# A decoder layer on one core: the second batch's attention up to C moved into the first batch's front, and later steps moved to new places

**Trace summary.** One profiled execution on the slowest core, in us unless ns is written; L12 is line 12 of the kernel. 1 busy time (PEld: TensorE's weight loads), 2 busy tenths in 40 slices (PEclk: granted clock), 3 DMA queues, 4 the chain that ended last, 5 costly groups with the idle time before them and its releaser, 6 DMA issues.

```text
span 218.1 us, 3893 instructions
## 1 busy us (share of the span) xinstructions
PE 175.1 (80%) x1284; PEld 122.8 (56%) x1284; DVE 145.8 (67%) x509; ACT 139.0 (64%) x261; POOL 81.6 (37%) x87
## 2 busy tenths in 40 slices
PE   7879998493696676778788969979999999999700
PEld 7659883170021010131341669969999999998600
DVE  2778738649999999998997478775533434474004
ACT  2150175982899999999898597393556656656200
POOL 2386500001200000221750122847788557688600
PEclk9999999969559889679658999999999999999955
DMA  4497999900000000000118199321459997445441
GB/s 128 148 277 225 299 288 284 241 17 0 0 2 3 0 0 0 0 0 5 49 49 231 78 389 374 45 24 38 149 107 353 364 287 192 52 45 80 37 144 48
DMA packets 33249, 27.56 MB, mean 126 GB/s; under 512 B 2239, under 2 KB 31165, under 8 KB 33229
## 3 DMA queue, kind: packets, MB, share of 16 engines
q1 hardware_dynamic: 27933, 24.06, 35.9%
q0 software_dynamic: 4720, 2.99, 10.1%
q10 hardware_dynamic: 576, 0.26, 0.5%
HBM read 10.41 MB, written 7.71 MB: 83 GB/s over the span
## 4 chain that ended last, share of the span: by engine, by line
PE 40%; DVE 35%; ACT 9%; DMA 6%; issue 4%; POOL 4%; POOLq 1%; SPq 0%; ACTq 0%; DVEq 0%
DVE ring L1083 12%; PE bank L838 9%; PE bank L848 9%; PE bank L689 6%; PE bank L753 5%; PE bank L859 5%; DVE ring L1080 5%; DMA total<-shared 3%; POOL total L511 3%; DVE stats L974 3%; ACT L643 2%; DMA hrow<-total 2%; DMA shared<-in_x_dram 2%; ACT ring L599 2%; PE bank L740 1%
## 5 line engine op out<-in xcount | busy, mean ns | idle before, releaser
L599 ACT ACTIVATE ring<-ring 128x1536 f32<-128x1536 f32 (+1 forms) x38 | 58.0, 1533 | 11.1 <-DVE ring L1083 8.7
L753 PE MATMUL bank<-ring,w_pad 128*32 128x512 f32 x308 | 50.5, 745 | 17.3 <-ACT ring L599 17.2
L511 POOL DMA_INDIRECT total<-shared x28 | 44.0, 1573 | 20.3 <-ACT shared L654 7.7
L1083 DVE TENSOR_SCALAR ring<-FT,txtT 128x512 f32<-128x512 f32 x104 | 43.1, 478 | 3.1 <-ACT FT L582 3.0
L442 POOL TENSOR_TENSOR rstd<-var_eps,minus_half 128x4 f32<-128x4 f32 x7 | 7.6, 1080 | 71.4 <-DVE var_eps L979 71.4
L753 PEld LDWEIGHTS bank<-ring,w_pad 128*32 128x32 f32 x308 | 8.1, 120 | 46.5 <-ACT ring L599 39.1
L1265 DVE COPY hT<-bank 128x128 f32<-128x128 f32 x30 | 8.7, 289 | 26.7 <-PE bank L689 26.4
L593 ACT ACTIVATE ring<-FT,txtT 128x512 f32<-128x512 f32 x35 | 24.7, 710 | 0.0
L499 POOL DMA_INDIRECT sent<-hrow,slot x16 | 15.6, 977 | 15.9 <-DVE slot L1194 11.6
L689 PE MATMUL bank<-ident 128*128 128x128 f32 x136 | 18.0, 299 | 1.5 <-POOL ident L434 1.5
L689 PEld LDWEIGHTS bank<-ident 128*128 128x128 f32 x136 | 17.5, 156 | 2.0 <-POOL ident L434 1.5
(11 more groups left out here) (202 smaller groups left out, 271.8 us busy)
## 6 DMA issues: line engine op xcount, KB each, us to landing
ring<-wall SPq DMA_DIRECT2D x14, 640.0 KB, 4.6
wall<-in_L_ffn_w_dram SPq DMA_DIRECT2D x24, 128.0 KB, 3.6
wall<-in_L_ffn_wg_dram SPq DMA_DIRECT2D x8, 256.0 KB, 3.8
sent<-pad_row SPq DMA_DIRECT2D x2, 975.0 KB, 8.8
total<-pad_row SPq DMA_DIRECT2D x5, 320.0 KB, 5.5
shared<-sent SPq DMA_DIRECT2D x2, 780.0 KB, 5.4
hrow<-total SPq DMA_DIRECT2D x4, 256.0 KB, 3.8
shared<-in_x_dram SPq DMA_DIRECT2D x2, 256.0 KB, 3.1
```

Source lines behind the costliest of these rows:

```text
L511: nc.gpsimd.indirect_dma_start(out=total[b][side], out_offset=bass.IndirectOffsetOnAxis(ap=hs[:, b, i, TOK:TOK + 1].bitcast(U32), axis=0), ...
L599: last = nc.scalar.activation(ring[:, slot, 0:n - by_act, :], ring[:, slot, 0:n - by_act, :], ACT.Tanh)
L753: mm = nc.tensor.matmul(bank[7][q * QW:(q + 1) * QW, :], w_pad[:, QW - 1 - row:2 * QW - 1 - row], ring[:, slot, i, :], start=(row == 0), s ...
L1083: ins = nc.vector.tensor_scalar(ring[:, slot, i, :], FT[:, b, :], txtT[:, b * T + t0 + i:b * T + t0 + i + 1], None, ALU.add)
```

**Old kernel.**

| | us |
|---|---|
| median of three runs | 219.57 |
| profiled execution, its own time | 219.87 |
| its span in the trace | 218.1 |

**Reference program.**

```python
def reference(x, ctx, mask, ...):
    x = x + attn(layernorm(x))       # linear attention, then a layernorm of its own
    x = x + xattn(layernorm(x), ctx) # additive cross-attention
    x = x + ffn(layernorm(x))        # top 2 of 8 experts

def attn(h):
    q, k, v = h @ Wq, h @ Wk, h @ Wv
    q = softmax(q, over features) * D ** -0.5
    k = softmax(k, over tokens)
    out = (q @ (k.T @ v)) @ Wo + bo
    return layernorm(h + out) * gamma + beta

def xattn(f, txt):
    # the large part: tanh of 512 x 77 x 128 per batch
    hid = tanh((txt @ Ws)[:, None, :, :] + (f @ W)[:, :, None, :] + b)
    att = softmax(hid @ w + mask, over the text)
    th = att @ txt
    return tanh(th @ Wcw) * f + tanh(th @ Wcb)
```

**Change tried.** The attention of batch 1 up to C (h0T, k, q, both exponentials, kE, AT, C and the copies of them) is issued in the front, between the steps of batch 0, on TensorE in place of a part of the dummy transposes. Batch 1's h0T and kE are now copied by ScalarE. The constants of the routing are copied before the groups too. The steps of batch 1 from the output on, and the steps of the end of batch 0, stand at other groups; other groups leave all rows to VectorE, and the groups whose rows are added from PSUM start two groups earlier.

```diff
         def rows_by_act(g):
-            return 0 if g >= GROUPS + 10 and not from_psum(g) else BY_ACT
+            return 0 if g in (GROUPS - 4, GROUPS - 3, 2 * GROUPS - 3, 2 * GROUPS - 2) else BY_ACT
         def from_psum(g):
-            return GROUPS + 13 <= g < GROUPS + 18
+            return GROUPS + 11 <= g < GROUPS + 16
...
-        attention_pe = {0: ["kq"], 3: ["kE"], 4: ["AT", "qE", "C"], 5: [5], 9: [8], 10: [9]}
-        attention_dve = {(2, 1): [1], (3, 0): ["k"], (3, 1): ["q"], (6, 0): ["kE"], (6, 2): ["r"], (7, 0): ["AT"],
-                         (7, 1): ["qE", "C"], (8, 0): [5], (9, 2): [6], (10, 0): [7], (11, 2): [8], (12, 1): ["h1T"],
-                         (14, 1): [9]}
+        attention_pe = {0: [5], 11: [8], 13: [9]}
+        attention_dve = {(6, 2): [5], (9, 1): [6], (12, 1): [7], (14, 0): [8], (15, 1): ["h1T"], (18, 0): [9]}
         N0 = GROUPS
-        end_pe = {N0 + 5: [6, 7], N0 + 7: [9], N0 + 11: [10], N0 + 12: [11, 12]}
+        end_pe = {N0 + 5: [6, 7], N0 + 7: [9], N0 + 14: [10], N0 + 15: [11], N0 + 16: [12]}
...
-        end_dve = {(N0 + 7, 0): [0], (N0 + 7, 2): ["max"], (N0 + 8, 1): [2, "sums"], (N0 + 9, 0): [4, "stats"],
-                   (N0 + 10, 1): [5], (N0 + 11, 0): [6], (N0 + 12, 0): [7, "used"], (N0 + 12, 2): [9, 8, "slots"],
-                   (N0 + 13, 0): ["we", "owner"], (N0 + 14, 0): [10], (N0 + 15, 2): [11], (N0 + 17, 1): [12]}
+        end_dve = {(N0 + 7, 0): [0], (N0 + 7, 2): ["max"], (N0 + 8, 2): [2, "sums"], (N0 + 9, 0): [4, "stats"],
+                   (N0 + 10, 0): [5], (N0 + 10, 1): [6], (N0 + 10, 2): [7, "used"], (N0 + 11, 0): [9, 8, "slots"],
+                   (N0 + 16, 0): ["we"], (N0 + 16, 1): ["owner"], (N0 + 18, 0): [10], (N0 + 19, 0): [11], (N0 + 19, 2): [12]}
...
 # ScalarE
-            for stage in range(STAGES):
+            for stage in (1, 2, "qexp", 3):
+                attention(0, stage)
+            for stage in (1, 2, "kE", "qexp"):
+                attention(1, stage)
+            for stage in (8, 9):
                 attention(0, stage)
...
             for g in range(GROUPS):
-                if g == 4:
-                    attention(1, 2)
                 tanh_group(g)
...
 # TensorE
             attention(0, 5)
+            attention(1, 1)
...
-            keep_clock(66)
+            keep_clock(4)
+            attention(1, "kq")
+            keep_clock(14)
+            attention(1, "kE")
+            keep_clock(6)
+            attention(1, "AT")
+            keep_clock(6)
             attention(0, 8)
             keep_clock(6)
             attention(0, 9)
-            keep_clock(36)
+            attention(1, "C")
+            attention(1, "qE")
+            keep_clock(20)
             pe.wait_ge(v["txt"], 1)
-            attention(1, 1)
...
 # VectorE, in the front (its loop over the stages of batch 0)
                 if stage == "C":
                     attention(1, 0)
+                if stage == 5:
+                    attention(1, "k")
+                if stage == 7:
+                    attention(1, "q")
...
-                if stage == 7:
+                if stage == 8:
+                    attention(1, "AT")
+                    attention(1, "r")
                     # copies of w_pad, cwcb and txtT, as before
...
+                    route_constants()
+                    attention(1, "C")
+                    attention(1, "qE")
...
             for g in range(1, GROUPS):
-                for i in range(GROUP - BY_ACT):
+                for i in range(GROUP - rows_by_act(g)):
                     for stage in attention_dve.get((g, i), []):
                         attention(1, stage)
-                    if (g, i) == (15, 0):
-                        route_constants()
                     add_row(g, i)
-            dve.wait_ge(v["txt"], 2)
+            dve.wait_ge(copied["FT"], 2)
```

More of the change, by code:

```diff
@@ L255, in decoder_layer_program @@
         v = {n: sem("v_" + n) for n in (
-            "cols", "WvT", "WvWo", "txt", "h0", "neg_kmax", "neg_qmax", "kE", "AT", "C", "h1", "added",
+            "cols", "WvT", "WvWo", "txt", "h0", "neg_kmax", "neg_qmax", "AT", "C", "h1", "added",
             "centred", "mask", "rhoT", "exp_in", "wsbs_pre", "x2", "h2", "h2T", "dtop", "probs", "used", "slot", "owner",
             "over_cols", "z", "hT", "we", "weT", "start", "match", "rows", "att", "first")}
-        copied = {n: sem("copied_" + n) for n in ("h0T", "qET", "h1T", "FT")}
+        copied = {n: sem("copied_" + n) for n in ("h0T", "kE", "qET", "h1T", "FT")}
         a = {n: sem("a_" + n) for n in (
@@ L558, in attention @@
                 A, Q, K, M = attention_banks[b]
-                if stage == 1 and b == 0:
+                if stage == 1:
                     act.wait_ge(t["h0T"], b + 1)
@@ L566, in attention @@
                                          accum_out=ksum[:, b:b + 1]).then_inc(a["kexp"], 1)
+                if stage == "kE":
+                    act.wait_ge(t["kE"], b + 1)
+                    nc.scalar.copy(kE[:].rearrange("p c d -> p (c d)"), A[:, :]).then_inc(copied["kE"], 1)
+                if stage == "qexp":
                     act.wait_ge(v["neg_qmax"], b + 1)
@@ L716, in attention @@
                 if stage == "AT":
-                    pe.wait_ge(v["kE"], b + 1)
+                    pe.wait_ge(copied["kE"], b + 1)
                     for c in range(C):
@@ L861, in tile_down, with keep_clock @@
                 mm.then_inc(t["y"], 1)
-            def keep_clock(n):
+            def keep_clock(n, free=bank[1]):
                 for _ in range(n):
-                    transposed(bank[5][:, 0:P], ident[:], P)
+                    transposed(free[:, 0:P], ident[:], P)
             pe.wait_ge(ident_ready, 1)
-            keep_clock(28)
+            keep_clock(28, bank[5])
             pe.wait_ge(attn_w_in, 64)
@@ L1005, in attention @@
                         norm_apply(("in", b), xs, h0[:, b], v["h0"], moments_in1, rstd_in1)
-                if stage == 1 and b > 0:
-                    dve.wait_ge(t["h0T"], b + 1)
-                    nc.vector.tensor_copy(h0T[:, :], A[:, :]).then_inc(copied["h0T"], 1)
                 if stage == "k":
@@ L1019, in attention @@
                     nc.vector.tensor_copy(kE[:].rearrange("p c d -> p (c d)"), A[:, :])\
-                        .then_inc(v["kE"], 1)
+                        .then_inc(copied["kE"], 1)
                 if stage == "qE" and b > 0:
```

**Outcome.** New time over old: 0.9557, so faster.

The kernel takes 210.41 us (median of 10 runs, 207.91 to 215.04) against 219.75 us before: 9.3 us less by the medians. The ratio is 0.9557, with a 95% interval from 0.9489 to 0.9625, which is 9.7 us less. Some executions of every kernel are slower than the rest; the medians hold all of them, and the ratios leave out those more than about 1.5% above the fastest. The forecast was 211 us, in a range from 207.5 to 215.5 us.

What follows compares the result with a forecast made beforehand. From 29 to 121 us ScalarE and VectorE together were taken to bound the kernel. VectorE's gain of 11 us, less 1.5 us and 1 us of costs, gave 8.5 us off 219.57 us: 211 us, range 207.5 to 215.5 us.

Steps and rivals of the forecast that it cites:

- The fourth wait becomes empty, since its input is ready long before.: Tanh stretch: VectorE's last of four waits for TensorE's second-batch attention steps, 1.21 us, was to vanish though its step stays there.
- VectorE gains some 11 us.: Tanh stretch, 29 to 121 us: VectorE sheds attention waits, about 3.5 us of copies and maxima, and 0.4 us for one row.
- So VectorE sets the gain.: Tanh stretch: ScalarE alone could give up 13.2 us (11.0 waits, 2.15 exponentials), so VectorE's some 11 us limits the gain.
- Another 1 us for new waits where the ring is full or TensorE is at a lower clock.: Allowance of 1 us, subtracted from the gain, for new waits at a full ring or a lower TensorE clock.
- 1.5 us in the front.: Cost: key maximum before first batch's x1, about 0.5 us; VectorE's copies of constants, C and q before second group, about 1.
- The feared chain: Front: ScalarE holds first batch's h1T and FT behind second's kE copy and exponentials, 1 to 2 us per link; about 218 us.
- The load of the sorted rows does not hold the experts, whose length stays.: After the tanh: first batch's slots come earlier by more than the stretch shrinks, so the experts are not delayed, length unchanged.
- The total of 8.5 us: Whole kernel: predicted net gain, 11 - 1.5 - 1 = 8.5 us off 219.57 us.

**Why the prediction was right.**

**The main cause.** The gain comes mainly from VectorE no longer standing before TensorE's attention steps of the second batch while it should add rows. Before, it stood for 7.7 us in six waits between 30 and 50 us, ScalarE waited 11.0 us for its rows over the whole stretch, 8.2 us of it in the first batch, and from 50 us on VectorE was full and could not make up the loss. With the attention up to C made in the front and TensorE's step to the attention's output behind group 0, these waits are gone, and ScalarE comes to the second batch at 68.01 us instead of 78.67 us. The forecast named this cause. Three kernels show it. With 7.2 us of waits put back into the changed kernel, and no work, it took 217.18 us: 7.3 us more by the ratios against one measurement of the changed kernel and 5.4 us against the other, and ScalarE came to the second batch 6.8 us later. With the attention moved alone, and a single wait of 4.58 us left, the kernel took 213.36 us. With that wait taken away too, and the end of the first batch and the split of rows at their old places, it took 208.66 us.

**The rivals.** The new places of the first batch's end and the new split of rows alone have a ratio of 0.9989. Together with the moved attention nothing of the gain needs them: without them the ratio is 0.9495, with them 0.9557 and 0.9644 in two measurements; whether they cost a little stays open, since the intervals overlap. Nor is TensorE's clock the gain: at one mean granted clock, 0.902, executions of before took 220.53 and 221.41 us and executions of after 214.01 and 214.70 us, some 6.6 us less; at 0.931 before took 219.82 to 220.97 us, and at 0.934 one execution of after took 209.19 us, some 11 us less.

**"The fourth wait becomes empty, since its input is ready long before."** This was VectorE's wait of 1.21 us for the attention's output. Right in the outcome, wrong in the reason. A ready input is not enough: TensorE's step must also stand early enough among its own. Left behind group 5, that step held VectorE for 4.58 us, longer than the 1.21 us of before, because VectorE came earlier. Setting it behind group 0, as the change does, took 4.2 us off by the ratios.

**"VectorE gains some 11 us."** The forecast added 6.9 us of waits, 3.5 us of VectorE's copies and maxima and a row of 0.4 us. The waits were sized well. The work was not: put back into the changed kernel without waits, 3.7 us of VectorE's work and 2.15 us of ScalarE's exponentials made ScalarE come to the second batch 2.7 us later, and nearly all of that is the exponentials. VectorE's work, which the sum counted in full, was worth some 0.6 us; ScalarE's exponentials, which the sum left out, were paid in full. The two errors nearly cancel, so that the sum came out close is in this part luck.

**"So VectorE sets the gain."** The forecast took the smaller of two sums, 11 us for VectorE and 13.2 us for ScalarE. VectorE sets it only in the second half. In an execution of the changed kernel that took 209.19 us ScalarE works without a gap from 40 to 70 us (10.00 of 10 us busy in each 10 us). In the rows of the second batch VectorE is behind again and ScalarE waits: it comes to them 10.7 us earlier, its last tanh ends 10.2 us earlier (110.8 for 121.0 us), so 0.5 us is given back.

**"Another 1 us for new waits where the ring is full or TensorE is at a lower clock."** The full ring did not come: no wait for a free place in the ring stands in VectorE's list. The lower clock did. VectorE waits at the first batch's routing, 0.76 us ahead of the logits and 0.90 us ahead of the tile counts (`tiles_k`), and ScalarE then stands 1.8 us behind it. The second of these waits goes with TensorE's clock. The two lines of each kernel, TensorE's scores ahead of the counts and VectorE's step on them, first in the execution of 209.19 us, then in the kernel with the waits back:

```profile
83.97 3.19 PE L757 MATMUL bank<-ring,w_pad 128*32 128x512 f32 x16
...
87.42 0.18 DVE L1182 TENSOR_TENSOR tiles_k<-bank,full_f 128x24 f32<-128x24 f32 x1 [0.90 <-PE bank L788]
```

```profile
90.91 1.92 PE L757 MATMUL bank<-ring,w_pad 128*32 128x512 f32 x16
...
93.44 0.18 DVE L1182 TENSOR_TENSOR tiles_k<-bank,full_f 128x24 f32<-128x24 f32 x1
```

The granted clock was 0.72 from 82 to 88 us in the first and 1.00 from 89 to 95 us in the second, where the wait is gone and ScalarE stands 0.9 us instead of 1.8 us. The wait for the logits is the same in both.

**"1.5 us in the front."** This was the price of the key maximum (0.5 us) and of the copies ahead of the second group (1 us). In the execution of 214.01 us it cost 0.7 us: FT starts 0.2 us later (28.48 for 28.29 us), and VectorE's first row 0.7 us later (29.74 for 29.08 us); in the execution of 209.19 us it was 0.9 us (29.93 us). Most of the added work lies in the shadow of waits that were there before. The feared chain, ScalarE holding FT behind the second batch's exponentials, did not come: its last exponential ends at 26.1 us, and TensorE's h1T releases the next copy at 26.68 us.

**"The load of the sorted rows does not hold the experts, whose length stays."** Right: in the execution of 214.01 us the slots are ready at 91.2 us instead of 101.7 us, and the load is issued at 103.42 us instead of 113.92 us. From the first copy of an expert's sum to the end of the span it is 94.7 us (112.60 to 207.3 us, in the execution of 209.19 us) and was 95.1 us (122.97 to 218.1 us).

The total of 8.5 us lies between the two measurements: 9.7 us and 7.8 us by the ratios. Errors of its terms that are smaller than that spread cannot be told from the times.

**What to carry to other kernels.**

Where two engines share a pipeline through a ring, look in the timeline of the one that feeds it for short waits inside its order, and for the stretch after which it is full: what it loses ahead of that stretch is mostly paid at the end (7.2 us of waits cost 5.4 to 7.3 us here). A wait for a step that stands behind a recent group of the reader costs the more, since it lasts until the lead in the ring is gone. A step strewn among such work must stand early enough in the order of the engine that makes it, too: when only the one that waits came earlier, its wait grew from 1.21 to 4.58 us. Work of the feeding engine is cheaper there as long as it has a lead (3.7 us cost some 0.6 us); work of the engine that is full is paid in full.

**What the runs showed of the hardware.**

TensorE's clock falls and rises within the stretch, and after the change this reaches the end time. In the changed kernel with the two waits put back, TensorE stood still for 6.50 us and then did three groups at about 1.93 us each; the next ones took 1.07 us. The group ahead of the standstill had already taken 1.81 us, so the fall did not need it. TensorE's timeline:

```profile
41.21 1.81 PE L757 MATMUL bank<-ring,w_pad 128*32 128x512 f32 x8 [0.92 <-ACT ring L601]
49.51 5.79 PE L757 MATMUL bank<-ring,w_pad 128*32 128x512 f32 x24 [6.50 <-ACT ring L601]
55.47 1.07 PE L757 MATMUL bank<-ring,w_pad 128*32 128x512 f32 x8 [0.17 <-ACT ring L601]
```

At the handover to the experts the clock differed between executions of one kernel. The stretch from 110 to 120 us, first of the changed kernel's execution of 214.01 us, then of the one of 209.19 us (busy time of TensorE, its weight loads, VectorE, ScalarE and GpSimd with instruction counts, granted clock, share and GB/s of DMA):

```profile
110.00:120.00 10.00, 9.62 (x44) 4.33 (x44) 3.40 (x10) 2.40 (x5) 0.56 (x1) 0.53 0.20 66
```

```profile
110.00:120.00 10.00, 8.24 (x68) 6.97 (x68) 6.38 (x17) 7.84 (x15) 1.18 (x2) 1.00 0.66 254
```

At 0.53 TensorE is nearly always at the lower of its levels (1.2 GHz), at 1.00 at the upper one (2.4 GHz). In the first it is busy for 9.62 us with 44 matmuls, in the second for 8.24 us with 68: there TensorE, and not ScalarE, sets the start of the experts. TensorE had not stood still for long ahead of it (9.48 us busy from 100 to 110 us, at a clock of 0.67); why the clock stayed low in that execution was not tried. The page "TensorE: Matmul & The Clock Gate" of the Trainium skill (section "What's actually happening") says that the gate on the clock takes only these two levels. The trace agrees as far as it goes, with 1.93 and 1.07 us for the same eight matmuls, 1.8 times as long. Why some groups take a time in between, such as the 1.81 us above, was not looked into.

VectorE's rows from PSUM are dearer than those from SBUF. Its timeline in the execution of 209.19 us:

```profile
59.72 9.59 DVE L1092 TENSOR_SCALAR ring<-FT,txtT 128x512 f32<-128x512 f32 x24
...
90.09 9.96 DVE L1089 TENSOR_SCALAR ring<-bank,txtT_xb 128x512 f32<-128x512 f32 x15
```

That is 0.40 us (9.59 / 24) and 0.66 us (9.96 / 15) for a row. The page "VectorE: DVE Perf Modes" of the Trainium skill (section "Why PSUM operands drop a tier") says that a PSUM operand in fp32 falls to the plain mode (1×); these rows agree in direction, at 1.7 times the time.
